# A graph attention kernel of two layers: in its last turn the reciprocals, one product job and one attended part take other places

**Trace summary.** The page is one execution under the profiler, slowest core; times in us unless marked ns, Lnnn a source line. Parts: engine busy times, 40 slices in busy tenths (PEclk is TensorE's granted clock), DMA queues, the critical chain, the costliest instruction groups (busy, mean ns, idle before and its releaser), DMA issues.

```text
span 1095.4 us, 28749 instructions
## 1 busy us (share of the span) xinstructions
PE 1085.8 (99%) x9912; PEld 981.3 (90%) x9912; DVE 866.4 (79%) x3046; ACT 815.7 (74%) x2379; POOL 557.1 (51%) x656
## 2 busy tenths in 40 slices
PE   9999999999999999999999999999999999999998
PEld 8898898988999888989889998889898899988987
DVE  7888787888887887878888878878788888787554
ACT  6787776776777867767768778677677687786765
POOL 5765544645545545346455455453464544554533
PEclk9999999999999999999999999999999999999999
DMA  5010011011011010110110110101101101100000
GB/s 181 24 37 16 25 33 35 14 36 35 23 35 35 14 36 24 34 36 13 35 35 24 35 34 14 35 23 35 36 13 35 35 23 35 33 16 25 23 11 30
DMA packets 47774, 34.88 MB, mean 32 GB/s; under 512 B 19472, under 2 KB 46864, under 8 KB 47632
## 3 DMA queue, kind: packets, MB, share of 16 engines
q1 hardware_dynamic: 47344, 33.04, 10.5%
q10 hardware_dynamic: 288, 0.00, 0.0%
HBM read 24.64 MB, written 8.39 MB: 30 GB/s over the span
## 4 chain that ended last, share of the span: by engine, by line
PE 90%; ACT 4%; DVE 2%; issue 1%; POOL 1%; DMA 0%; SPq 0%; DVEq 0%; POOLq 0%; ACTq 0%
PE jobs L1196 35%; PE head L1188 14%; PE head L1165 13%; PE head L1196 12%; PE head L1126 10%; PE jobs L1126 5%; PE head L1277 2%; ACT probs L534 2%; ACT probsT L543 1%; POOL probs L389 0%; DVE probs L751 0%; POOL weights_lo L382 0%; DMA weights<-in_w 0%; ACT qk_hi L575 0%; ACT attn_hi L550 0%
## 5 line engine op out<-in xcount | busy, mean ns | idle before, releaser
L389 POOL TENSOR_TENSOR probs<-probs,inverse 128x512 f32<-128x512 f32 x384 | 395.1, 1053 | 463.0 <-DVE inverse L762 416.9
L534 ACT ACTIVATE probs<-probs,shift 128x256 f32<-128x256 f32 x768 | 379.8, 497 | 90.8 <-DVE shift L751 90.8
L751 DVE CUSTOM_DVE_ANT_0 probs<-head,mask 128x256 f32<-128x256 f32 x768 | 271.3, 418 | 1.5 <-PE head L1165 1.3
L543 ACT ACTIVATE probsT<-head 128x512 f32<-128x512 f32 x384 | 195.3, 589 | 1.9 <-PE head L1188 1.8
L1188 PE MATMUL head<-identity,probs 128*128 128x128 f32 x1536 | 179.0, 273 | 0.2 <-POOL probs L389 0.2
L1188 PEld LDWEIGHTS head<-identity,probs 128*128 128x128 f32 x1536 | 170.5, 141 | 4.4 <-POOL probs L389 0.5
L534 ACT ACTIVATION_READ_ACCUMULATOR probs<-probs,shift 128x1 f32 x768 | 144.5, 188 | 0.0
L1165 PE MATMUL head<-qk_hi 64*128 64x256 f32 x768 | 117.7, 302 | 0.8 <-DVE qk_lo L839 0.7
L1126 PE MATMUL head<-probsT,values 128*64 128x256 f32 x1008 | 116.3, 382 | 1.3 <-ACT probsT L543 1.3
L835 DVE TENSOR_TENSOR qk_lo<-jobs,qk_hi 128x512 fp32r<-128x512 f32 x95 | 62.9, 687 | 68.6 <-ACT qk_hi L575 68.5
L1196 PE MATMUL jobs<-h0T_hi,weights_hi 128*128 128x256 f32 x380 | 109.1, 287 | 0.3 <-DVE h0T_lo L884 0.3
(11 more groups left out here) (132 smaller groups left out, 2702.6 us busy)
## 6 DMA issues: line engine op xcount, KB each, us to landing
x_in<-in_x SPq DMA_DIRECT2D x32, 256.0 KB, 3.0
x_again<-in_x SPq DMA_DIRECT2D x32, 256.0 KB, 2.8
out_x<-y SPq DMA_DIRECT2D x31, 256.0 KB, 2.2
adj<-in_adj SPq DMA_DIRECT2D x64, 64.0 KB, 2.7
weights<-in_w SPq DMA_DIRECT2D x8, 128.0 KB, 3.3
weights<-in_w SPq DMA_DIRECT2D x1, 768.0 KB, 8.2
weights<-in_w SPq DMA_DIRECT2D x1, 512.0 KB, 5.8
weights<-in_wo SPq DMA_DIRECT2D x1, 512.0 KB, 6.7
```

Of the source, the lines that this page charges most:

```text
L389: pool.tensor_tensor(head, head, inverse[:, S % 2, h, :].unsqueeze(2).to_broadcast([P, T, N]), ALU.mult).then_inc(probs_written, 1)
L534: last = act.activation(head, head, ACT.Exp, bias=shift[:, S % 2, h, t:t + 1], scale=-1.0, accum_out=sums[:, S % 2, h, t:t + 1])
L543: act.activation(probsT[:, S % 2, h, :, :], head_bank[h][:, :].rearrange("p (t n) -> p t n", t=T), ACT.Copy).then_inc(probsT_written, 1)
L751: last = dve.tensor_tensor_reduce(out=probs[:, k, h, t, :], in0=head_bank[h][:, t * N:(t + 1) * N], in1=mask[:, t, :], scale=-SCALE, scala ...
```

**Old kernel.**

| what | value |
| --- | --- |
| median of three runs | 1097.18 us |
| the profiled execution's own time, and its span | 1097.24 us, 1095.4 us |
| TensorE (PE) busy | 1085.8 us, 99% of the span |
| VectorE (DVE) busy | 866.4 us, 79% |
| ScalarE (ACT) busy | 815.7 us, 74% |
| GpSimd (POOL) busy | 557.1 us, 51% |
| granted TensorE clock | mean 1.0; 9 tenths or more in every slice |
| chain that ended last, by engine | PE 90%, ACT 4%, DVE 2% |

**Task.**

```python
def _L0_gnn_ref(x, graph_mask, gamma, beta, w_qkv, w_out, b_out):
    h = layernorm(x) * gamma + beta
    q, k, v = split(h @ w_qkv.T)                       # 8 heads of 64
    scores = where(mask | eye, einsum('bihd,bjhd->bhij', q, k) * SCALE, MIN_SCORE)
    out = einsum('bhij,bjhd->bihd', softmax(scores), v)
    return out.reshape(bsz, seq_len, INNER) @ w_out.T + b_out

def _L1_gnn_ref(x, adjacency_mask, Wq, Wk, Wv, Wo, bo):
    q, k, v = split_heads(x @ Wq), split_heads(x @ Wk), split_heads(x @ Wv)   # 4 heads of 64
    sim = where(adjacency_mask, einsum('bhid,bhjd->bhij', q, k) * scale, neg)
    out = einsum('bhij,bhjd->bhid', softmax(sim), v)
    return merge_heads(out) @ Wo + bo

h = maximum(_layernorm(x), 0.0)
x = x + _L0_gnn_ref(h, adj, ...)
h = maximum(_layernorm(x), 0.0)
x = x + _L1_gnn_ref(h, adj, ...)
return x
```

**Modification.** In turn G - 1 layer 1's output products, `out1`, come ahead of the queries and keys `qk1` and not behind them, on TensorE and VectorE alike; the second pair of `qk1` goes to bank `jobs[1]` and no longer to that of head 2. Behind the loop the attended parts 1 and 0 go to `jobs[0]`, and their wait is for the turned heads 0 and 1 of the last step and for `out1`, where it was for all six heads; the banks of `last_out0` move to `head_bank[5]` and `head_bank[4]`. VectorE takes the reciprocal of head 0 ahead of the scores of head 3, and that of head 1 between the first residual sum and its statistics. Waits follow the banks.

```diff
@@ -102,7 +102,8 @@
         return exists(g) and not (g == G - 1 and j[0] in ("out0", "turn1", "qk1", "v1", "out1"))
 
 
-    FIRST_BANKS = {(0, ("qk0", 2)): 3, (0, ("turn0", 0)): 1, (0, ("qk0", 0)): 0, (1, ("qk0", 1)): 1, (2, ("v0", 0)): 1}
+    FIRST_BANKS = {(0, ("qk0", 2)): 3, (0, ("turn0", 0)): 1, (0, ("qk0", 0)): 0, (1, ("qk0", 1)): 1, (2, ("v0", 0)): 1,
+                   (G - 1, ("qk1", 1)): 1}
 
     def bank_of(j, n=None):
         return FIRST_BANKS.get((n, j), JOBS[j][1])
@@ -315,8 +316,11 @@
         def attention_part(part, tile0, tile1):
             return tile0[:, 2 * part - 2:2 * part, :] if part else tile1[:, :, :]
 
-        def attended_part(part):
-            return attended[part][:, :].rearrange("p (q n) -> p q n", q=2)
+        def attended_bank(n, part):
+            return jobs[0] if n == G and part < 2 else attended[part]
+
+        def attended_part(n, part):
+            return attended_bank(n, part)[:, :].rearrange("p (q n) -> p q n", q=2)
 
         @block.sync
         def _(sp):
@@ -547,7 +551,7 @@
                 if not part_exists(n, part):
                     return
                 act.wait_ge(attended_done, parts_to(n, part))
-                act.activation(attention_part(part, attn0_hi, attn1_hi), attended_part(part),
+                act.activation(attention_part(part, attn0_hi, attn1_hi), attended_part(n, part),
                                ACT.Copy).then_inc(attn_high, 1)
 
             def job(n, j):
@@ -765,7 +769,7 @@
                 if not part_exists(n, part):
                     return
                 dve.wait_ge(attn_high, parts_to(n, part))
-                dve.tensor_tensor(attention_part(part, attn0_lo, attn1_lo), attended_part(part),
+                dve.tensor_tensor(attention_part(part, attn0_lo, attn1_lo), attended_part(n, part),
                                   attention_part(part, attn0_hi, attn1_hi).bitcast(F32),
                                   ALU.subtract).then_inc(attn_low, 1)
 
@@ -1025,34 +1029,32 @@
                 norm0_apply(n + 2)
                 if n > 2:
                     make_mask0(n + 1)
-                if n < G - 1:
-                    job(n, ("out1", 0))
+                job(n, ("out1", 0))
                 job(n, ("qk1", 0))
                 job(n, ("qk1", 1))
                 if n > 2:
                     job(n, ("qk0", 0))
                 if n == 2:
                     make_mask0(n + 1)
-                if n == G - 1:
-                    job(n, ("out1", 0))
 
 
             S = STEPS * G
             attended_low(G, 1)
             attended_low(G, 2)
-            take_scores(S, (0, 1, 2, 3))
+            take_scores(S, (0, 1, 2))
+            invert(S, 0)
+            take_scores(S, (3,))
 
             dve.wait_ge(residual0_written, G)
             dve.wait_ge(residual1_written, G - 1)
             dve.wait_ge(last_out0_done, 1)
-            dve.tensor_tensor(x_mid[:, 0, :], jobs[0][:, 0:D], residual0[:, 0, :],
+            dve.tensor_tensor(x_mid[:, 0, :], attended[1][:, 0:D], residual0[:, 0, :],
                               ALU.add).then_inc(last_mid_written, 1)
+            invert(S, 1)
             dve.wait_ge(last_mid_written, 1)
             dve.bn_stats(stats[:, 2, 0, :], x_mid[:, 0, :])
-            invert(S, 0)
-            invert(S, 1)
             dve.wait_ge(last_out0_done, 2)
-            dve.tensor_tensor(x_mid[:, 1, :], attended[1][:, D:2 * D], residual0[:, 1, :],
+            dve.tensor_tensor(x_mid[:, 1, :], attended[0][:, D:2 * D], residual0[:, 1, :],
                               ALU.add).then_inc(last_mid_written, 1)
             dve.wait_ge(last_mid_written, 2)
             dve.bn_stats(stats[:, 2, 1, :], x_mid[:, 1, :]).then_inc(mid_stats, 1)
@@ -1110,9 +1112,14 @@
                             pe.wait_ge(job_drained[bank_of(("v0", t), n - 1)], drained(n - 1, ("v0", t)))
 
 
-                    pe.wait_ge(probsT_written, heads_to(S - 2, HEADS - 1 if part else HEADS - 2))
+                    if n == G and part < 2:
+
+                        pe.wait_ge(probsT_written, heads_to(S - 2, 1))
+                        pe.wait_ge(job_drained[0], drained(G - 1, ("out1", 0)))
+                    else:
+                        pe.wait_ge(probsT_written, heads_to(S - 2, HEADS - 1 if part else HEADS - 2))
                     if part == 2:
-                        before = (n, ("qk0", 2)) if exists(n) else (n - 1, ("v0", 1))
+                        before = (n, ("qk0", 2)) if exists(n) else (n - 1, ("qk1", 1))
                         pe.wait_ge(job_drained[1], drained(*before))
                     for i, (made, q) in enumerate(part_pairs(n, part)):
                         for t in range(T):
@@ -1123,7 +1130,7 @@
                                 else:
                                     c = PAIR * (2 * part - 2 + i) + HEAD * e
                                     v = values0[:, (n - 1) % 2, t, c:c + HEAD]
-                                last = pe.matmul(attended[part][HEAD * e:HEAD * (e + 1), i * N:(i + 1) * N],
+                                last = pe.matmul(attended_bank(n, part)[HEAD * e:HEAD * (e + 1), i * N:(i + 1) * N],
                                                  v, probsT[:, made % 2, 2 * q + e, t, :],
                                                  start=(t == 0), stop=(t == T - 1))
                     last.then_inc(attended_done, 1)
@@ -1142,7 +1149,7 @@
                         if n - 1 == G:
                             pe.wait_ge(last_qk1_low, q + 1)
                         else:
-                            pe.wait_ge(job_drained[bank_of(("qk1", q))], drained(n - 1, ("qk1", q)))
+                            pe.wait_ge(job_drained[bank_of(("qk1", q), n - 1)], drained(n - 1, ("qk1", q)))
                         hi, lo = qk1_hi[:, q, :], qk1_lo[:, q, :]
                     else:
                         p = q + 1 if u else 0
@@ -1286,9 +1293,8 @@
             def last_out0():
 
                 pe.wait_ge(attn_low, parts_to(G, 2))
-                pe.wait_ge(job_drained[0], drained(G - 1, ("out1", 0)))
                 for t in range(T):
-                    to = attended[1] if t else jobs[0]
+                    to = attended[0] if t else attended[1]
                     last = products(to[:, t * D:(t + 1) * D],
                                     both(attn0_hi, attn0_lo, lambda a, c: a[:, c, t * P:(t + 1) * P]),
                                     both(wo0_hi, wo0_lo, lambda a, c: a[:, c, :]), PAIRS0)
@@ -1305,7 +1311,7 @@
             def last_qk1():
                 pe.wait_ge(last_h1T_low, 1)
 
-                pe.wait_ge(last_mid_written, 1)
+                pe.wait_ge(attn_low, parts_to(G, 0))
                 pe.wait_ge(job_drained[1], drained(G, ("v1", 0)))
                 for p in range(PAIRS1):
                     for half in range(2):
@@ -1423,10 +1426,12 @@
             pe.wait_ge(probsT_written, heads_to(S - 1, HEADS - 1))
             score(S)
             last_out0()
+
+            pe.wait_ge(attn_low, parts_to(G, 1))
             attend(G, (0,))
             job(G, ("v1", 0))
 
-            pe.wait_ge(last_mid_written, 2)
+            pe.wait_ge(last_mid_written, 1)
             last_turn1()
             turn_probs(S, heads=(0, 1, 2))
             last_qk1()
@@ -1435,6 +1440,8 @@
 
             pe.wait_ge(last_qk1_low, 1)
             job(G, ("out1", 0))
+
+            pe.wait_ge(last_mid_written, 2)
             attend(G + 1)
             last_v1()
             turn_probs(S + STEPS)
```

**Estimate beforehand.** TensorE, busy 99% of the span, was taken to bound the kernel; filling its last-turn waits gives 0.50 + 1.04 + 0.78 = 2.3 us, perhaps 2.6 with pipeline restarts, so 1094.7 us was expected, between 1094.2 and 1095.5.

**Effect.** Run time stayed within half a per cent, down by 0.26%.

The changed kernel took 1094.33 us (median of 11 runs, 1094.2 to 1094.56) where the kernel before took 1097.18 us (11 runs, 1097.05 to 1097.62): 2.85 us less, a ratio of 0.9974 with a 95% interval of 0.9965 to 0.9983. The span of the profiled execution fell from 1095.4 to 1092.6 us.

What follows compares the result with a forecast made beforehand.

Steps and rivals of the forecast that it cites:

- First step: Last turn, ahead of the queries: output products fill TensorE's 0.50 us wait; worth 0.5 us, a little more with refilled pipeline.
- head 1's should be read out by then: Last turn, transposes behind the queries: head 1's bank should be read out when they follow at once; no size given.
- Second step: Last turn, first attended part: needs only heads 0 and 1, so TensorE's 1.04 us wait goes; worth 1.0 to 1.1 us.
- Third step: Last layer norm: earlier reciprocal frees GpSimd before the moments; norm about 0.85 us earlier, TensorE's wait of 0.78 us gone.
- The moments, forecast 0.1 us later: Last layer norm: the moments come some 0.1 us later for the reciprocals' new places.
- the restart: TensorE's pipeline restarts at the three waits: perhaps 2.6 us gained in all where the idle times sum to 2.3 us.
- everything behind only shifts: Behind the three waits of the last turn: a chain that only shifts, with no gain or loss of its own.
- The loss that was feared: Last turn: transposes meet unread query banks; copies, attended parts and norm slip about 2.5 us, 1097.4 us; slower 0.03.

**Why the prediction was right, and which term was too small.**

The forecast was 1094.7 us, from 1094.2 to 1095.5 us, and faster by over 0.2% with a chance of 0.75; the measured time is 1094.33 us, 2.85 us or 0.26% less than before, and 0.37 us under the forecast.

**The main cause.** TensorE, busy 99% of the span, stood idle three times in the last turn, for 0.50, 1.04 and 0.78 us, and after the change all three are gone with the same 9912 products: ready work now stands in the first, the second asks for two copied heads and not six, and the rows that the third waited for come earlier. Counted from one fixed point ahead of the changed code, the start of the attended products near 1035 us, to the last addition the turn fell from 57.32 to 54.46 us, which is the whole 2.85 us. With one part undone the turn grew from 54.46 to 55.26 us (output products back behind the queries), 55.78 us (first attended part waiting for all six copied heads) and 55.44 us (reciprocals back), and each time TensorE waited in that part's place and not in the other two.

**First step: the output products fill the wait ahead of the queries.** The mechanism is right, its size was too small. The forecast was that layer 1's output products, which need nothing new, would run while TensorE waits for the queries' input, worth 0.5 us and a little more; the transposes behind the queries came 0.78 us earlier by the two traces, and with that order undone a wait of 0.48 us was back and the transposes came 0.76 us later. The difference is in how a wait is measured. The kernel before had these products around the wait:

```profile
1051.74 0.40 PE L1196 MATMUL jobs<-weights_hi,h0T_lo 128*128 128x512 f32 x1
1052.64 0.39 PE L1196 MATMUL head<-h1T_hi,weights_hi 128*128 128x256 f32 x1 [0.50 <-DVE h1T_lo L843]
1052.86 0.28 PE L1196 MATMUL head<-h1T_lo,weights_hi 128*128 128x256 f32 x1
1052.98 0.28 PE L1196 MATMUL head<-h1T_hi,weights_lo 128*128 128x256 f32 x1
```

The last product ahead of the wait started at 1051.74 and lasted 0.40 us to 1052.14, and only from there is the idle time of 0.50 us counted. In the changed kernel the next product starts 0.24 us after the start of such a product (1052.03 after 1051.79), so 0.16 us of overlap were lost in front of the wait; and the first product behind the wait held the next one back 0.22 us where a running stream has 0.12 us. Together 0.50 + 0.16 + 0.10 = 0.76 us. The Trainium skill, in TensorE: Matmul & The Clock Gate, under "Step-by-step: what each phase is for", says that the drain of one matmul overlaps the fill of the next in a back-to-back stream, and that a lone one cannot hide it. The trace agrees: products of 0.28 us start 0.12 us apart when nothing is waited for.

The bank that moved with it is a condition, not a detail. The forecast said that head 2's bank was no longer held by a query and that head 1's should be read out by then. The latter held by 0.34 us: VectorE had read it at 1056.32 (the row below), and head 1's transposes, which stand behind head 0's four of 0.11 us from 1056.21 on, begin at about 1056.66, an estimate.

```profile
1055.63 0.69 DVE L843 TENSOR_TENSOR qk_lo<-head,qk_hi 128x512 fp32r<-128x512 f32 x1 [1.35 <-ACT qk_hi L581]
```

With the new order but the old bank the transposes stopped after heads 0 and 1 for 0.63 us, and the kernel took 1094.88 us, no better than with the old order (1094.73 us).

**Second step: the first attended part needs only two heads and a free bank.** Right in mechanism and size: forecast 1.0 to 1.1 us, measured 1.11 us. The part starts straight behind the transposes. Head 1's copy ends about 2 us before the sixth, at 1057.98 against 1059.94, and the second part, which needs all six, stands behind some 1.8 us of the first part's products. With the wait for six heads put back, alone, TensorE stood 1.21 us and the kernel took 1095.32 us. The other bank is part of this step by the code: before, the part was written into the bank from which the sixth head is copied, so it could not start ahead of that copy. No run puts that bank back alone.

**Third step: an earlier reciprocal starts GpSimd before the moments are there.** Right in mechanism, too small in size: the forecast had the norm come 0.85 us earlier and only 0.78 us of it, the idle time, count; the normalized rows began 0.92 us earlier, and their transposes gained 0.93 us. GpSimd works in its list's order, so its two normalizations of 1.0 us each stood ahead of the variance term, and they could not start before a reciprocal that VectorE took only after the first statistics. Counted from VectorE's first pass over the last scores (1065.71 before, 1063.88 after), head 0's reciprocal came 1.49 us earlier (2.06 against 3.55 us), and the normalized rows began 0.92 us earlier (5.85 against 6.77 us):

```profile
1072.48 0.73 DVE L824 TENSOR_SCALAR h<-x_mid,moments,ln_scale 128x256 f32<-128x256 f32 x2 [1.73 <-POOL ln_scale L399]
...
1069.73 0.73 DVE L828 TENSOR_SCALAR h<-x_mid,moments,ln_scale 128x256 f32<-128x256 f32 x2 [0.80 <-POOL ln_scale L403]
```

(the first row before the change, the second after it). The moments, forecast 0.1 us later, did not move: they started at 4.51 us against 4.57 us, since both reciprocals had stood ahead of them in the old order too. TensorE took up all of the 0.92 us: its last product ahead starts at 1070.47, the normalized rows are done at 1070.46, and the transposes start at 1070.61. They started 0.15 us behind the rows before the change too, and products follow each other at 0.12 us. So the rows and TensorE's own products now arrive almost together, and an estimate from these starts is that moving the norm further forward alone would bring some 0.02 us. Both reciprocals moved, and no run tells what each is worth alone. With both moved in the kernel before and nothing else changed, its turn fell from 57.32 to 56.39 us and only this wait went.

**The sum.** The forecast added the idle times, 0.50 + 1.04 + 0.78 = 2.3 us, and allowed 2.6 us with restarts of TensorE's stream of products; 1094.7 us lies between the two. Measured are 0.78 + 1.11 + 0.93 + 0.04 = 2.86 us by the traces. The term that was too small is the restart, put at 0.3 us for all three without a row behind it; it is 0.78 + 1.11 + 0.93 - 2.32 = 0.50 us in fact. That everything behind only shifts was right: the 0.04 us lie within what the traces repeat. The loss that was feared, transposes that meet a full bank and copies that slip by about 2.5 us, did not come. With the second query pair left in head 2's bank it came, but smaller: the wait was 0.63 us and the turn grew by 0.88 us. Undone one at a time the three parts cost 0.80 + 1.32 + 0.98 = 3.10 us of the turn, 0.24 us more than together; 0.17 us of that is the longer wait for the six copies, 1.21 against 1.04 us, and the rest is no more than the traces vary. Why that wait is longer is not settled.

**What to carry to other kernels.**

In a kernel whose bottleneck engine is busy 99% of the time, list that engine's few waits and ask of each what ready work could stand in it, and which bank or buffer would then be met too early; the order and the bank are one change. A wait on TensorE cost more than its idle time in the profile, here 0.07 to 0.28 us more each; read it from start to start. An engine off the critical path that works in order can hold a short critical operation behind long ones; start the long ones earlier, as two reciprocals of some 0.16 us each, moved forward, did here for 0.93 us.

**What the runs showed of the hardware that was not expected.**

What a wait cost beyond its idle time differed by what stood around it: 0.28 us ahead of the queries, 0.15 us at the transposes of the normalized rows, 0.07 us between transposes and attended products. At that last place even an unbroken stream shows little overlap, since the transposes end at 1058.99 and the attended products start at 1058.92.

Identical code ahead of 1035 us came out up to 0.58 us apart between eight traces (1035.16 to 1035.74 us at the same products), more than the 0.05 us by which the last turn repeated. Part of it may lie between executions of one kernel: the trace that begins latest, 1035.74 us, is of an execution that took 1096.49 us, where the median of that kernel's ten was 1096.06 us. What moves it was not looked into.
